# Three feed-forward jobs per recurrence chunk instead of 3.75, and two loads on ScalarE's DMA queue instead of SyncE's

**Trace summary.** How to read it: one execution, slowest core, us unless ns; L and a number is a source line. 1 busy time by engine, 2 the same in 40 slices (tenths; PEclk the granted TensorE clock), 3 DMA queues, 4 the chain that set the end, 5 groups by cost and what they waited for, 6 DMA issues and landing times.

```text
span 4898.6 us, 44351 instructions; the slowest of 8 cores (4855.6 to 4898.6 us)
## 1 busy us (share of the span) xinstructions
PE 3194.0 (65%) x15056; PEld 1481.4 (30%) x15056; DVE 989.1 (20%) x1702; ACT 527.6 (11%) x1021; POOL 640.0 (13%) x721
## 2 busy tenths in 40 slices
PE   0003677777761878885879878896414888518888
PEld 0001333333320333332434434343311333203333
DVE  1233434343530111111111111111310000000000
ACT  0110122222210111110111111111100000000000
POOL 0101143334320000000000000000010000200000
PEclk9997799999985988887989889898557999759999
DMA  7762123232219544436343354254566455645554
GB/s 155 165 165 44 25 71 57 66 57 67 57 53 192 124 104 93 108 88 136 87 106 96 77 121 96 80 105 88 124 115 118 130 130 133 127 104 130 128 131 99
DMA packets 698813, 508.58 MB, mean 104 GB/s; under 512 B 428000, under 2 KB 630752, under 8 KB 692448
## 3 DMA queue, kind: packets, MB, share of 16 engines
q1 hardware_dynamic: 473584, 196.29, 18.6%
q0 software_dynamic: 69360, 181.49, 18.0%
q10 hardware_dynamic: 155648, 127.96, 10.2%
HBM read 337.83 MB, written 176.16 MB: 105 GB/s over the span
## 4 chain that ended last, share of the span: by engine, by line
PE 40%; DMA 19%; DVE 11%; SPq 9%; POOL 8%; issue 6%; ACT 4%; ACTq 2%; DVEq 1%; POOLq 0%
PE pb L714 12%; PE pb L722 11%; SPq L986 5%; PE pb L572 4%; PE pb L1040 4%; DMA raws<-wqg 4%; PE pb L965 4%; DMA stl<-s_sp 4%; DMA raws<-wqu 3%; POOL swp L604 3%; DMA xb<-x 2%; PE pb L838 2%; DVE tmp L618 2%; DVE tmp L610 2%; ACTq L1001 2%
## 5 line engine op out<-in xcount | busy, mean ns | idle before, releaser
L714 PE MATMUL pb<-xnT,wgT 128*128 128x512 bf16 x2816 | 727.2, 417 | 99.5 <-DVE Am L787 65.3
L572 PE MATMUL pb<-ws,xnT 128*128 128x512 bf16 x2880 | 663.9, 391 | 114.4 <-DVE tmp L599 114.3
L722 PE MATMUL pb<-xnT,wuT 128*128 128x512 bf16 x2816 | 659.1, 389 | 101.0 <-DVE gub L735 82.7
L1040 PE MATMUL pb<-wdT,guTm 128*128 128x512 bf16 x2464 | 534.1, 379 | 0.0
L572 PEld LDWEIGHTS pb<-ws,xnT 128*128 128x128 bf16 x2880 | 284.2, 100 | 492.6 <-issue 186.8
L714 PEld LDWEIGHTS pb<-xnT,wgT 128*128 128x128 bf16 x2816 | 285.9, 105 | 470.9 <-issue 229.8
L722 PEld LDWEIGHTS pb<-xnT,wuT 128*128 128x128 bf16 x2816 | 280.0, 100 | 453.0 <-issue 135.8
L1040 PEld LDWEIGHTS pb<-wdT,guTm 128*128 128x128 bf16 x2464 | 241.1, 98 | 290.7
L965 PE MATMUL pb<-wos,yTm 128*128 128x512 bf16 x960 | 240.6, 417 | 122.1 <-DMA yTm<-yt_sp 122.1
L469 PE MATMUL pb<-xnT,wgb 128*16 128x512 bf16 x64 | 18.3, 449 | 416.0 <-DMA xnT<-xn_sp 401.6
L731 POOL TENSOR_TENSOR gub<-upsb,gsb 128x512 bf16<-128x512 bf16 x88 | 101.3, 1151 | 1268.5 <-ACT upsb L728 1268.3
(11 more groups left out here) (107 smaller groups left out, 2198.7 us busy)
## 6 DMA issues: line engine op xcount, KB each, us to landing
guTm<-gu_sp ACTq DMA_DIRECT2D x64, 704.0 KB, 9.3
raws<-wqg POOLq DMA_DIRECT2D x11, 2048.0 KB, 20.2
wg_sp<-raws POOLq DMA_DIRECT2D x11, 2048.0 KB, 8.0
raws<-wqu POOLq DMA_DIRECT2D x11, 2048.0 KB, 16.6
wu_sp<-raws POOLq DMA_DIRECT2D x11, 2048.0 KB, 8.9
gu_sp<-gub ACTq DMA_DIRECT2D x176, 128.0 KB, 2.3
raws<-wqd POOLq DMA_DIRECT2D x16, 1408.0 KB, 11.9
wd_sp<-raws POOLq DMA_DIRECT2D x16, 1408.0 KB, 5.8
```

The costliest lines, as they stand in the source:

```text
L572: P.mm_group([(lambda e, k=k, m=m, sl=sl, pbank=pbank: e.matmul(pb[pbank][:, 0:512], xnT[:, k * L + m * 128:k * L + (m + 1) * 128], wslot[ ...
L714: P.mm_group([(lambda e, k=k, t=t, tb=tb, sl=sl: e.matmul(pb[6][:, 0:512], wgT[sl][:, k * FS + t * 128:k * FS + (t + 1) * 128], xnT[:, k * ...
L722: P.mm_group([(lambda e, k=k, t=t, tb=tb, sl=sl: e.matmul(pb[7][:, 0:512], wuT[sl][:, k * FS + t * 128:k * FS + (t + 1) * 128], xnT[:, k * ...
L1040: e.matmul(pb[pbank][:, 0:DDS], guTm[msl][:, kh * 256 + mi * 128:kh * 256 + (mi + 1) * 128], wdT[j][:, kh * DDS:(kh + 1) * DDS], start=(kh ...
```

**Timings so far.**

| what | value |
|---|---|
| time, median of 2 runs | 4962.58 us (4928.96 to 4996.19) |
| time of the profiled execution | 4900.46 us |
| its span on the slowest core | 4898.6 us (cores 4855.6 to 4898.6) |
| TensorE matmul busy | 3194.0 us, 65% |
| VectorE busy | 989.1 us, 20% |
| GpSimd busy | 640.0 us, 13% |
| ScalarE busy | 527.6 us, 11% |
| chain that ended last, by engine | TensorE 40%, DMA 19%, VectorE 11%, SyncE's queue 9%, GpSimd 8% |

**Reference program.**

```python
xn = _layernorm(x, axis=-1)
# recurrence: q, k, v = xn @ W; rope; phi = elu + 1; beta = clip(sigmoid(xn @ Wg + bg))
def step(carry, inp):
    S, z = carry
    S = S * b_t[..., None, None] + pk_t[..., :, None] * v_t[..., None, :]
    z = z * b_t[..., None] + pk_t
    numer = jnp.einsum('bhd,bhde->bhe', pq_t, S)
    denom = jnp.sum(pq_t * z, axis=-1, keepdims=True) + EPS
    return ((S, z), numer / denom)
...
s = y @ Wo + bo
# feed-forward, W = (wq - 128) * scale
g = _silu(_qlinear(silu(_qlinear(xn, gate)) * _qlinear(xn, up), down))
x = x + s * g
```

**Modification.** The feed-forward job at the end of `phase_rest`, taken in three of four chunks, is deleted; the jobs that it would have taken run in later chunks. The load of `yTm` in `emit_s4` and that of `stl` in `emit_s6_mp` are issued in ScalarE's stream instead of SyncE's.

```diff
@@ phase_rest(g, c)
                         st_f[:, g * HG * 129:(g + 1) * HG * 129], AF.Copy),
                         reads=[stfB], writes=[stbB])
-                    if c % 4 != 3:
-                        emit_ffn(1)
@@ emit_s4(half, m)
-                P.dma("sp", lambda e, m=m, msl=msl: e.dma_start(yTm[msl][:], yt_sp[m, :, :]),
+                P.dma("se", lambda e, m=m, msl=msl: e.dma_start(yTm[msl][:], yt_sp[m, :, :]),
                       reads=[yt_spB[m][g2] for g2 in range(NG)],
                       writes=[yTmB[msl]], sem=f"dym{msl}")
@@ emit_s6_mp(gg, mp, last)
-                        P.dma("sp", lambda e, m=m, n2=n2, ii=ii: e.dma_start(
+                        P.dma("se", lambda e, m=m, n2=n2, ii=ii: e.dma_start(
                             stl[ii][:], s_sp[m * 128:(m + 1) * 128, n2 * DDS:(n2 + 1) * DDS]),
                             reads=[s_spB[m][hf]], writes=[stlB[ii]], sem=f"dsl{ii}")
```

**Predicted.** In the recurrence stage TensorE was taken as bounded by feed-forward jobs plus what each chunk adds. Terms of +15, +40 to +80, +30 and -31 us gave some +40 us of 4963 after a discount: 5000 us, range 4870 to 5090.

**Effect.** New time over old: 1.0292, so slower.

The change makes the kernel slower: 5089.55 us, median of 11 runs (5048.21 to 5312.7), against 4973.6 us, median of 10 runs of the kernel before (4905.55 to 5259.62); the ratio is 1.0292, 95% interval 1.0244 to 1.034. (The ratios compare undisturbed runs alone; the medians and ranges also hold some runs in which one half of the chip had a lower clock.) The profiled execution has a span of 5082.3 us where the kernel before had 4898.6 us.

The account below looks back on a forecast made before the run.

Parts of the forecast that it names:

- the size of the hold: Recurrence stage: TensorE has one job less to run through VectorE's wait for a preparation's load; +40 to +80 us.
- slack that it could not see: Whole sum: a discount for unseen slack, leaving some +40 us of 4963.
- Filled instead of bare chunks: Recurrence stage: about 12 chunks pass from bare (8.8 us) to filled (10 us extra, estimate); +15 us.
- strongest way to the other side: Recurrence stage: fill hides the chain nearly wholly, 12 x 8.8 us plus 31 us saved, neither new wait real; 4830 us.
- second gap in each of 14 pairs of tiles: Last stage: second yTm load stands behind the first tile's stores on ScalarE's queue; +2 us per pair, +30 us.
- the first pair of each half under the weight transposes: Last stage: the first pair's 15.54 us of L965 work can run under the weight transposes, once per half; -31 us.

**Why the prediction was wrong.**

The prediction was 5000 us, most likely within 2% of before: a change of some +40 us, 0.8%. The kernel took 5089.55 us, 2.9% more than before (ratio 1.0292, interval 1.0244 to 1.034). The direction of the sum and its main mechanism were right, and a size was off. That the range, 4870 to 5090 us, still holds the measured time by half a microsecond is luck: its upper end was not worked out from a sum.

**Main cause.** Every second chunk a weight preparation makes VectorE wait for a load that GpSimd issues in its own order, behind its last feed-forward product (the hold). With 15 jobs per four chunks, the job ahead of a preparation was GpSimd's in some chunks and VectorE's in others; with exactly 6 per two chunks it is GpSimd's every time. The load then goes out late, VectorE's own product for the next job stands behind the hold, and TensorE waits for it: 24 waits of 200.5 us in all against 9 of 82.7 us before, on the same core. One wait costs no more than it did, 8.4 against 9.2 us on average; there are more of them. Swapping the turns of the two engines, with TensorE's stream unchanged, took the kernel from 5089.55 to 4790.31 us and removed those waits. With the loads issued two chunks ahead in both kernels, which also removed them, deleting the job cost 28.8 us of the recurrence stage in place of 140.5; so about 112 us, four fifths, is the hold.

**The step that failed: the size of the hold.** The prediction named this mechanism and gave it +40 to +80 us: 12 preparations, half of a job to a whole job (7 us) each. Then it took about half of the whole sum (+54 to +94 us) off for slack that it could not see. Measured, the hold is about 112 us. On core 1 it adds up so: 15 more waits (24 less 9; 12 in the chunks counted on and 3 in chunks that had been bare) come to 117.8 us, 7.9 us each; the matmuls of L722 (the up products of the jobs), slower after such waits, take 679.2 us instead of 653.3, +25.9 us; and the waits at L832 (a small transpose in the chunk's chain), in which the other preparations had shown before, fall by 25.1 us. That is +118.6 us. So the count was 12 instead of 15, the price was half of a job to a whole one instead of 7.9 us, the slower matmuls were left out of this term, and there was no ground for the discount. The code alone gave the turns: counting jobs up to each preparation shows that they are even every time, and that the deletion therefore puts all preparations into the dearer case.

**Filled instead of bare chunks.** The prediction put 12 chunks that change from bare to filled at +15 us, from a bare chunk of 8.8 us and a filled one's extra of 10 us. With the hold taken away on both sides, the deletion costs 28.8 us: right in sign, half in size. What it left out is a wait in every filled odd chunk, where by the code the next job's matmuls write the bank from which VectorE still has to read the chunk's scores (`Am`, L787): 30 waits of 116.2 us against 24 of 75.4 us on core 1, with the loads two chunks ahead in both. The 32 moved jobs then save 173.7 us in the first three head groups (5.4 us each) and cost 226.8 us in the fourth (7.1 us each): even without the hold, a fourth job in a chunk runs partly in time that is idle anyway. The prediction's strongest way to the other side, in which filling the bare chunks hides their chain (4830 us), is not borne out.

**The two loads on the other queue.** The prediction had +30 us for a second gap in each of 14 pairs of tiles and -31 us for the first pair of each half under the weight transposes. Both were right in kind and low in size, and they nearly cancel. The period of a pair (from the first silu of the final gate to that of the next pair, median over cores) goes from 63.9 to 66.7 us, +40 us over 14 pairs. The stretches from the start of each half to the last silu of its first pair go from 206.1 and 190.5 to 183.4 and 162.6 us, -51 us together. The other kernels give the same: with the loads moved the period is 66.7 to 67.2 us, without 63.0 to 64.0 us. The last stage as a whole takes 1306.7, 1314.4 and 1309.7 us in the three kernels with the loads moved, and 1311.8, 1299.7 and 1299.1 us in the three without: 1310.3 against 1303.5 us on average, +7 us, which is less than kernels of one kind differ. The waits on core 1 from the end of the recurrence stage to the end, kernel before:

```profile
PE pb L958 <- DMA yTm<-yt_sp: 304.7, 2, 152.5
PE pb L965 <- DMA yTm<-yt_sp: 122.1, 14, 10.1
```

and kernel after:

```profile
PE pb L963 <- DMA yTm<-yt_sp: 165.6, 30, 8.2
PE pb L1028 <- DMA wdT<-wd_sp: 142.4, 7, 22.2
PE pb L956 <- DMA yTm<-yt_sp: 81.7, 2, 54.5
```

The start of a half did not go away: most of it is now a wait for wdT, the transposed weights. The Trainium skill, DMA: Bandwidth & Descriptors, section Issuing engines are not separate DMA queues, says that issuing from several engines saves only the time of issue, since all DMAs run on the same 16 engines. The sum here, +7 us, does not speak against that, but it is no test of it: two larger effects cancel in it, and both come from what the load stands behind, as in the 8.82 us of gap that became 3.97 and 6.40 us. The two loads were not moved alone; the whole change (1.0292) and the deletion alone (1.0226) have intervals that overlap, so by the times their share stays open between nothing and about 1.5%, and by the last stage of the traces, the only one that has these loads, it is about 7 us.

**What to carry to other kernels.**

When pieces of work alternate between two engines, changing how many fall into a loop changes which engine has the piece next to each other step of the loop; count this by the code before you price the change. Here it turned 9 waits into 24. A load that goes out just before its consumer comes up in another engine's in-order stream holds everything behind the consumer on that engine (here VectorE 17.24 us and TensorE 13.08 us for one load): issue it one round ahead, and look for such idle rows ("VectorE idle, released by a DMA") also on an engine that is only 20% busy. Filler work taken away from a place saves its busy time less the idle time that it ran in: here, with the new holds counted in, 2.5 us of a job of about 7, and 5.4 us with the holds removed.

**What the runs showed of the hardware that was not expected.**

The mean granted clock is lower with the holds, and the matmuls are slower. The recurrence stage on core 1 (stretch, its length, busy us and count of TensorE matmul, weight load, VectorE, ScalarE and GpSimd, granted clock, DMA share, GB/s), kernel after:

```profile
1609.00:3733.00 2124.00, 1571.44 (x7960) 751.87 (x7960) 351.07 (x661) 245.14 (x455) 135.50 (x143) 0.86 0.43 94
```

and with the turns of GpSimd and VectorE swapped:

```profile
1586.00:3454.00 1868.00, 1519.70 (x7960) 738.37 (x7960) 350.66 (x661) 244.36 (x454) 135.57 (x143) 0.89 0.51 107
```

The same 7960 matmul records take 51.74 us less of busy time at a mean granted clock of 0.89 instead of 0.86; the stage is 256 us shorter, so by the profile's busy times a fifth of the gain is faster matmuls and the rest is idle time gone. With the loads issued two chunks ahead the clock of this stage rose likewise, from 0.86 to 0.89 in the kernel after and from 0.85 to 0.88 in the kernel before.
